# Carried states of a recurrent mixer on VectorE instead of GpSimd, with five neighbours at other places in the order

**Profiler page.** How to read it: one execution, slowest core, us unless ns; L and a number is a source line. 1 busy time by engine, 2 the same in 40 slices (tenths; PEclk the granted TensorE clock), 3 DMA queues, 4 the chain that set the end, 5 groups by cost and what they waited for, 6 DMA issues and landing times.

```text
span 1015.2 us, 38883 instructions
## 1 busy us (share of the span) xinstructions
PE 722.9 (71%) x16816; PEld 548.3 (54%) x16816; DVE 822.4 (81%) x1630; ACT 448.7 (44%) x613; POOL 445.4 (44%) x581
## 2 busy tenths in 40 slices
PE   3249557877678768786877777875887788735488
PEld 2236345656456556565656555654665566524456
DVE  5744986899968997899789987899689979996632
ACT  2174343726273536345453636453733545430232
POOL 3000663284435643374329442654437433943700
PEclk9578877999689978789779968997978978965589
DMA  5102200220021102210112002110211011010001
GB/s 188 47 18 88 91 0 26 68 67 28 6 89 47 44 7 74 65 46 6 44 51 68 27 24 71 47 44 7 91 47 46 6 45 43 5 30 3 4 3 42
DMA packets 19112, 44.52 MB, mean 44 GB/s; under 512 B 3072, under 2 KB 9360, under 8 KB 18800
## 3 DMA queue, kind: packets, MB, share of 16 engines
q1 hardware_dynamic: 18928, 41.82, 13.2%
HBM read 39.13 MB, written 2.49 MB: 41 GB/s over the span
## 4 chain that ended last, share of the span: by engine, by line
DVE 32%; PE 27%; issue 22%; ACT 8%; POOL 6%; DMA 0%; DVEq 0%; ACTq 0%; POOLq 0%
DVE ZS L1161 11%; PE ps L443 10%; DVE rec_t L1157 6%; DVE ps L1186 6%; PE ps L543 5%; PE ps L459 3%; ACT pd L774 3%; POOL rt_hi L1010 2%; POOL C L1000 2%; PE ps L520 2%; DVE AB L1186 2%; DVE E L1227 2%; PE ps L744 1%; ACT AB L776 1%; PE ps L733 1%
## 5 line engine op out<-in xcount | busy, mean ns | idle before, releaser
L443 PE MATMUL ps<-V,w_ring 128*128 128x256 f32 x1024 | 286.6, 434 | 44.6 <-ACT raw L828 19.1
L443 PEld LDWEIGHTS ps<-V,w_ring 128*128 128x128 f32 x1024 | 212.6, 216 | 93.7 <-issue 38.7
L818 ACT ACTIVATE sq<-ps 128x512 f32<-128x512 f32 x128 | 75.9, 596 | 185.7 <-PE ps L443 185.3
L1161 DVE TENSOR_TENSOR ZS<-ZS,rec_t 128x128 f32<-128x128 f32 x512 | 149.9, 331 | 0.0
L1157 DVE TENSOR_TENSOR rec_t<-AB,ZS 128x128 f32<-128x128 f32 x512 | 148.4, 328 | 0.3
L543 PE MATMUL ps<-C,raw 32*32 32x32 f32 x8192 | 101.6, 208 | 50.7 <-issue 36.2
L1000 POOL TENSOR_TENSOR C<-AB,raw 128x1024 f32<-128x1024 f32 x32 | 75.5, 2385 | 132.2 <-DVE AB L1186 132.2
L543 PEld LDWEIGHTS ps<-C,raw 32*32 32x32 f32 x8192 | 92.1, 120 | 71.8 <-issue 71.8
L1037 POOL TENSOR_TENSOR st_all<-hist,kin 128x128 f32<-128x128 f32 x64 | 70.2, 1097 | 110.3 <-ACT kin L873 105.9
L459 PE MATMUL ps<-sq,band 128*32 128x256 f32 x512 | 78.5, 434 | 27.3 <-ACT sq L818 27.3
L828 ACT ACTIVATE raw<-ps 128x512 f32<-128x512 f32 x128 | 75.2, 593 | 33.5 <-PE ps L543 31.0
(11 more groups left out here) (158 smaller groups left out, 1319.8 us busy)
## 6 DMA issues: line engine op xcount, KB each, us to landing
w_ring<-in_w_bc SPq DMA_DIRECT2D x64, 512.0 KB, 3.6
x_scratch<-raw SPq DMA_DIRECT2D x1, 1024.0 KB, 3.9
xt<-in_x SPq DMA_DIRECT2D x8, 128.0 KB, 2.1
out_y<-C SPq DMA_DIRECT2D x4, 256.0 KB, 2.3
x<-x_scratch SPq DMA_DIRECT2D x7, 128.0 KB, 3.4
coef<-in_sel SPq DMA_DIRECT2D x1, 512.0 KB, 5.1
w_conv<-in_conv_w SPq DMA_DIRECT2D x1, 512.0 KB, 4.4
w_ring<-in_w SPq DMA_DIRECT2D x2, 256.0 KB, 3.1
```

Of the source, the lines that this page charges most:

```text
L443: mm = pe.matmul(ps[:, 6 + u % 2, TB * i:TB * i + TB], weights[:, half, P * g4:P * g4 + P], V[:, half, :], start=(half == 0), stop=(half = ...
L818: act.activation(sq[:, u % 3, :], ps[:, 6 + u % 2, :], ACT.Square).then_inc(sq_ready, 1)
L1161: dve.tensor_tensor(two_ways(ZS, *new, r), two_ways(ZS, *old, r), rec_t[:, gh], op).then_inc(rec_a, 1)
```

**Old kernel.**

| what | value |
|---|---|
| time, median of 3 runs | 1014.93 us (1010.97 to 1016.95) |
| the profiled execution: time, span | 1017.04 us, 1015.2 us |
| mean granted clock of TensorE | 0.83 |
| busy: VectorE (DVE), TensorE (PE), ScalarE (ACT), GpSimd (POOL) | 822.4, 722.9, 448.7, 445.4 us |
| chain that ended last: DVE, PE, "issue", ACT, POOL | 32%, 27%, 22%, 8%, 6% |
| GpSimd's state additions L1037 and products L1042 | 70.2 us, 65.4 us |
| VectorE's recursion, L1157 and L1161 | 148.4 us, 149.9 us |

**Task.**

```python
proj = einsum('btd,od->bto', layernorm(x), W_in)          # gate, value_raw, dt and kd
value = silu(conv4(value_raw))
bc = einsum('bti,oi->bto', value, W_bc)                   # Bz, Bx, Cz, Cx for each head, 32 states each
bc = bc / (sqrt(sum(bc * bc, axis=-1)) + EPS)
def step(carry, inp):
    z, s = carry
    S = 1.0 / (1.0 + dt * k + dt * dt * A)
    z = S * (z - dt * A * s + dt * (Bz * u))
    s = s + dt * z + dt * (Bx * u)
    y = einsum('bhn,bhnd->bhd', Cz, z) + einsum('bhn,bhnd->bhd', Cx, s)
...
x = x + einsum('bti,oi->bto', (y + skip * value) * silu(gate), W_out)
x = x + ffn(layernorm(x))
```

**Change tried.**

`states` goes from GpSimd to VectorE, as 26 instructions (`state_step`), of which one stands after the multiplications and one after the additions of each half pair of the recursion, from the instruction number `ST_FIRST` on; the two components of a product or sum are one instruction. Those of the last block stand in a row behind the normalisation at the end. In blocks after the first, the reciprocal (`row_scales`) is hooked ahead of pair 2 instead of 4, the values (`turn_values`) ahead of pair 5 instead of 2, and the Newton step of the inverse products stands ahead of the shears. `mask_scores(b, 1)` stands two products and their operands later in `operands`, TensorE's last scale stands ahead of the last quarter of the scores, and in the first block the second half of `d_rows` has a PSUM bank pair of its own.

```diff
@@ GpSimd: states(b) removed; links(b) gets
+                pool.wait_ge(st_ready, 9 * b + 1)
@@ TensorE
-            def d_rows(b, gh):
+            def d_rows(b, gh, bank=6):
...
+                scale(b, 7)
                 scores(b, 0, 3)
...
-                scale(b, 7)
...
-            value(0, 5)
-            d_rows(0, 0)
+            d_rows(0, 0, 4)
+            pe.wait_ge(d_out, 1)
+            value(0)
@@ VectorE: coefficients(b, inverse_first)
+                if not inverse_first:
+                    shears()
                 dve.wait_ge(pi_ready, b + 1)
                 dve.tensor_tensor(bt[:, 1:], pd[:, 1:], pi[:, 1:], ALU.mult).then_inc(newton, 1)
                 dve.wait_ge(newton, 2 * b + 1)
                 dve.scalar_tensor_tensor(out=pi[:, 1:], in0=bt[:, 1:], scalar=2.0, in1=pi[:, 1:],
                                          op0=ALU.subtract, op1=ALU.mult, reverse0=True).then_inc(newton, 1)
+                if inverse_first:
+                    shears()
@@ VectorE: recursion(b, between, states), ST_FIRST = 14
                             dve.tensor_tensor(rec_t[:, gh], m, two_ways(ZS, *src, r), ALU.mult).then_inc(rec_m, 1)
+                        if states and ST_FIRST <= n < ST_FIRST + 26:
+                            state_step(b - 1, n - ST_FIRST)
                         for gh in range(2):
...
                             dve.tensor_tensor(two_ways(ZS, *new, r), two_ways(ZS, *old, r), rec_t[:, gh],
                                               op).then_inc(rec_a, 1)
+                        if states and ST_FIRST <= n + 1 < ST_FIRST + 26:
+                            state_step(b - 1, n + 1 - ST_FIRST)
...
+            def state_carried(b):
+                dve.wait_ge(st_ready, 9 * b + 1)
+                dve.wait_ge(psi_ready, 10 * b + 10)
+                dve.tensor_tensor(part[:, :, :].rearrange("p i k g d -> p i (k g) d"), carry_rows.unsqueeze(1).broadcast_to([P, 2, 2 * G, DH]),
+                                links_of(across, 0), ALU.mult).then_inc(st_step, 1)
+            def state_begun(b):
+                dve.wait_ge(st_step, 17 * b + 1)
+                dve.tensor_tensor(st[0][:, :], part[:, :, 0], part[:, :, 1], ALU.add).then_inc(st_ready, 1)
+            def state_entered(b, c):
+                if c == 0:
+                    dve.wait_ge(kin_ready, 2 * b + 2)
+                dve.wait_ge(st_ready, 9 * b + c + 2)
+                dve.tensor_tensor(st_t, st[c][:, :].rearrange("p k g d -> p (k g) d"),
+                                kin[:, c].rearrange("p k g d -> p (k g) d"), ALU.add).then_inc(st_step, 1)
+            def state_linked(b, c):
+                dve.wait_ge(st_step, 17 * b + 2 * c + 2)
+                dve.tensor_tensor(st_zs.rearrange("p i k g d -> p i (k g) d"), st_t.unsqueeze(1).broadcast_to([P, 2, 2 * G, DH]),
+                                links_of(across, c + 1) if c + 1 < CH else links_of(to_end, CH), ALU.mult).then_inc(st_step, 1)
+            def state_moved(b, c):
+                dve.wait_ge(st_step, 17 * b + 2 * c + 3)
+                dve.tensor_tensor(st[c + 1][:, :], st_zs[:, :, 0], st_zs[:, :, 1], ALU.add).then_inc(st_ready, 1)
@@ VectorE: block_steps
-                hooks = {2: turn_values, 4: lambda b: row_scales(b, 0)}
+                hooks = {2: lambda b: row_scales(b, 0), 5: turn_values} if before else {13: lambda b: row_scales(b, 0), 14: turn_values}
...
-                coefficients(b)
-                recursion(b, hooks)
+                coefficients(b, before)
+                recursion(b, hooks, before)
...
-                operands(b, 1, after_e=lambda: after_e(1), after_t=lambda: mask_scores(b, 1))
+                operands(b, 1, after_e=lambda: after_e(1), after_scale=lambda: mask_scores(b, 1))
...
             layernorm(0, EARLY, 0, 0)
+            for n in range(26):
+                state_step(NB - 1, n)
             mask_scores(NB - 1, 2)
```

More of the change, by code:

```diff
@@ L116, in mixer_kernel @@
         across = sb("across", [P, 2, 2, G, CH])
-        part = sb("part", [P, 2, 2, G, CH])
+        part = sb("part", [P, 2, 2, G, DH])
         E = sb("E", [P, 2, 2, HU])
@@ L134, in mixer_kernel @@
         raw_flat = raw[:, :, :, :].rearrange("p q h u -> p q (h u)")
-        st_t, st_z, st_s = (st_all[:, i].rearrange("p (k g d) -> p k g d", k=2, g=G) for i in range(3))
+        st_t = st_all[:, 0].rearrange("p (a d) -> p a d", d=DH)
+        st_zs = st_all[:, 1:3].rearrange("p i (k g d) -> p i k g d", k=2, g=G)
+        carry_rows = carry[:, :].rearrange("p k g d -> p (k g) d")
         st = [hist[:, c] for c in range(CH)] + [carry]
@@ L143, in mixer_kernel, with links_of @@
         VD = E[:, 1, 1, 0:HU // 2]
+        def links_of(x, c):
+            return x[:, :, :, :, c].rearrange("p i k g -> p i (k g)").unsqueeze(3).broadcast_to([P, 2, 2 * G, DH])
         def over_time(x):
@@ L268, in mixer_kernel @@
         RT = 4
+        ST_FIRST = 14
         UNITS = ((2, 0), (3, 0), (2, 1), (3, 1), (0, 0), (1, 0), (0, 1), (1, 1))
@@ L400, in d_rows @@
                         pe.wait_ge(v_ready, 2 * b + 2)
-                else:
+                elif bank == 6:
                     pe.wait_ge(d_out, 2 * b + 1)
@@ L404, in d_rows @@
                     g = 4 * gh + g4
-                    mm = pe.matmul(ps[:, 6 + g4 // 2, TB * (g4 % 2):TB * (g4 % 2) + TB],
+                    mm = pe.matmul(ps[:, bank + g4 // 2, TB * (g4 % 2):TB * (g4 % 2) + TB],
                                    coef[:, P * g:P * g + P], x4[:, :], start=True, stop=True)
@@ L758, in _, with d_copy @@
         def _(act):
-            def d_copy(b, gh):
+            def d_copy(b, gh, bank=6):
                 act.wait_ge(d_mm, 2 * b + 2 - gh)
@@ L763, in d_copy @@
                 act.activation(d_rows_of[:, HG * gh:HG * gh + HG, 1:].rearrange("p (g c) l -> p g l c", c=CH),
-                               over_time(psf[:, 3072:4096]), ACT.Copy).then_inc(d_out, 1)
+                               over_time(psf[:, 512 * bank:512 * bank + 1024]), ACT.Copy).then_inc(d_out, 1)
             def d_copies(b):
@@ L871, in inputs_moved @@
                 act.wait_ge(kin_mm, 2 * b + gh + 1)
-                act.wait_ge(st_ready, 18 * b + 1)
+                act.wait_ge(st_ready, 9 * b + 1)
                 act.activation(kin[:, :, :, 4 * gh:4 * gh + 4, :].rearrange("p c k g d -> p c k (g d)"),
@@ L876, in spread_states @@
             def spread_states(b, c):
-                act.wait_ge(st_ready, 18 * b + 2 * c + 9)
+                act.wait_ge(st_ready, 9 * b + c + 5)
                 if c or not isinstance(b, int) or b:
@@ L949, in _ @@
             d_copy(0, 1)
-            value(0, 5)
-            d_copy(0, 0)
+            d_copy(0, 0, 4)
+            value(0)
             act.wait_ge(x4_stored, 64)
@@ L1101, in _ @@
             with pool.Fori(1, NB) as b:
-                states(b - 1)
                 operand_sums(b)
-            states(NB - 1)
         @block.vector
@@ L1116, in running_products, with coefficients, shears @@
                                        ).then_inc(pd_ready, 1)
-            def coefficients(b):
-                dve.wait_ge(pd_turned, b + 1)
[L1120 to L1127, removed]
+            def coefficients(b, inverse_first):
+                def shears():
+                    dve.wait_ge(ec_pool, EP * b)
+                    for g in range(G):
+                        r = slice(CH * g, CH * g + CH)
+                        if g % 4 == 0:
+                            dve.wait_ge(dt_mm, 2 * b + 1 + g // 4)
+                        dve.scalar_tensor_tensor(out=alpha[:, :, r], in0=over_time(slot(g // 4))[:, g % 4],
+                                                 scalar=a_ch[:, g:g + 1], in1=pd[:, 0:L, r], op0=ALU.mult,
+                                                 op1=ALU.mult).then_inc(coef_used, 1)
+                dve.wait_ge(pd_turned, b + 1)
+                if not inverse_first:
+                    shears()
                 dve.wait_ge(pi_ready, b + 1)
@@ L1132, in coefficients, with recursion @@
                                          op0=ALU.subtract, op1=ALU.mult, reverse0=True).then_inc(newton, 1)
+                if inverse_first:
+                    shears()
                 dve.wait_ge(newton, 2 * b + 2)
                 for gh in range(2):
+                    dve.wait_ge(dt_mm, 2 * b + 1 + gh)
                     dve.tensor_tensor(steps(bt, gh, 1), over_time(slot(gh)), steps(pi, gh, 1),
                                       ALU.mult).then_inc(coef_used, 1)
-            def recursion(b, between):
+            def recursion(b, between, states):
                 dve.wait_ge(coef_used, 10 * b + 10)
@@ L1162, in recursion, with state_step @@
                                               op).then_inc(rec_a, 1)
+                        if states and ST_FIRST <= n + 1 < ST_FIRST + 26:
[21 more added lines that the diff above has]
+                dve.tensor_tensor(st[c + 1][:, :], st_zs[:, :, 0], st_zs[:, :, 1], ALU.add).then_inc(st_ready, 1)
```

(12 more changed lines are left out.)

**After the run.** The edit saved 3.8% of the run time.

| | before | after |
|---|---|---|
| time, median | 1014.76 us | 975.36 us |
| ratio, 95% interval | | 0.9615 (0.9583 to 0.9646) |
| the profiled execution: time, span | 1017.04 us, 1015.2 us | 974.13 us, 972.3 us |
| mean granted clock of TensorE | 0.83 | 0.865 |
| busy: VectorE, TensorE, ScalarE, GpSimd | 822.4, 722.9, 448.7, 445.4 us | 829.2, 717.9, 447.6, 280.7 us |

The kernel is 39.4 us faster; 989 us had been forecast. VectorE is busy 6.8 us longer, so the gain is waiting time, and the place of the waits tells where it lies. The mean granted clock of TensorE rose as well, from 0.83 to 0.865, but TensorE's busy time fell by only 5.0 us, and the clock does not order the times of the kernel before, of which one execution took 1013.61 us at 0.827 and another 1016.22 us at 0.844; no run holds the clock fixed, so a share of it in the gain is not excluded.

What follows compares the result with a forecast made beforehand. VectorE was taken to hold the path in middle blocks of 109.6 us; 10.5 less 5 less 2 gives 3.5 us a block, 25 us over seven, plus 1 or 2 us for the first block's bank: 989 us, range 970 to 1010.

Steps and rivals of the forecast that it cites:

- merely moving them is a loss of 2 us a block: Middle blocks: 26 new VectorE instructions cost 7 us, taking states off GpSimd returns about 5 us, a 2 us loss.
- ten slow groups of 0.5 us: VectorE's recursion: about ten of 32 groups take about 1.3 us instead of 0.81 us while GpSimd carries states.
- 3.5 us a block: Net gain per block from the new order: 10.5 less 5 less 2, giving 25 us over seven blocks.
- 10.5 forecast: Most that VectorE's waits can return per block: second mask 5.87 us, values 3.08 us, shears 1.54 us.
- some 4 us: New VectorE wait per block for ScalarE's inverse products, which can start only a little over 1 us earlier.
- About 1 us for the first row scale: New VectorE wait per block at the first row scale, about 1 us, set against the gain.
- 1 or 2 us: First block: gain given by its second PSUM bank.
- the wait of about 3 us that the forecast priced: VectorE's wait ahead of the values, 3.08 us, to be covered by other work put ahead of it.
- The rival: Inverse products, TensorE, chunk inputs set the period; waits return, states' 2 us a block remain: 1029 us; slower had chance 0.12.
- GpSimd rests: VectorE's recursion: the condition under which four muls and adds take 0.81 us, against about 1.3 us while GpSimd carries states.

**Why the prediction was right, and what it missed.**

**The main cause.** Two moves in the order of the work make the kernel faster, not the states' new engine. VectorE's second mask of the scores, which waited about 6 us for TensorE in seven of the eight blocks (5.39 to 6.42 us), now stands behind four more products of VectorE, with the scale that these products need put ahead of the last scores; and in the first block the values, ahead of which VectorE stood idle for 16.13 us, come twelve pairs of the recursion later, with the reciprocal one pair ahead of them. A kernel with these two moves alone and the states left on GpSimd ran at 0.9643 of before (0.9608 to 0.9678); the whole change ran at 0.9615 (0.9583 to 0.9646). Taken back one at a time, the mask and its scale cost 17 to 20 us, the first block's hooks 10 to 12 us.

**The states: "merely moving them is a loss of 2 us a block".** The direction held; the size and the reason did not. The forecast set 7 us of new instructions in a block against 5 us returned by a recursion that GpSimd no longer disturbs. The trace has 6.9 us on both sides: the recursion of a middle block fell from 33.5 to 26.6 us. The forecast counted ten slow groups of 0.5 us; the whole excess over 0.81 us a group (32 groups, 25.9 us) was 7.6 us. On VectorE's own time the move is even. With only the states moved the kernel took 1.0055 of before (1.0025 to 1.0086), about 5.6 us more, and with only the states put back on GpSimd it ran at 0.9578 (0.9522 to 0.9635), not told apart from the whole change. So the change named in the title pays nothing here, and by itself costs about half a per cent.

Half or more of that cost, as the profiled executions show it, lies where the forecast put nothing, with the last block's states. Behind the last scan the profiled execution is 3.1 us longer with the states alone moved (of 4.3 us in all) and 3.6 us shorter with the states alone put back (of 7.2 us). Part of this stands behind the second normalisation: there the 26 state instructions are a row of 9.6 us, where VectorE otherwise waits 5.50 us for the scores of the third mask, and the mask comes later (20.5 us behind the start of the normalisation against 18.1 us with the states on GpSimd):

```profile
913.18 0.42 DVE L1164 TENSOR_TENSOR part<-carry,across 128x256 f32<-128x256 f32 x1
...
922.82 1.22 DVE L1270 TENSOR_TENSOR E<-ps,causal 128x1024 f32<-128x1024 f32 x1
```

With the states on GpSimd, all else as after:

```profile
914.95 1.23 DVE L1292 TENSOR_TENSOR E<-ps,causal 128x1024 f32<-128x1024 f32 x1 [5.50 <-PE ps L548]
```

From the start of that normalisation to the end it is 1.8 us more with the states alone moved and 1.7 us less with them alone put back. The rest of the loss is not placed.

The Trainium skill says in "SBUF — State Buffer", section "Who interferes with whom", that a VectorE instruction with two SBUF inputs contends with a GpSimd instruction that reads SBUF. The trace agrees: 0.81 us a group of the recursion without GpSimd, 1.30 us while GpSimd carried the states. The Trainium skill also says in "GPSIMD Engine Reference", section "Engine selection", that elementwise work belongs on VectorE, GpSimd being about twice as slow with two inputs. By the price of an instruction that agrees: the state products take 0.48 us on average for 128x256 on VectorE and 0.53 us for 128x128 on GpSimd, there with the waiting that a GpSimd span holds. The time of this kernel did not follow the price: with the states alone moved it rose by half a per cent.

**The middle blocks: 3.5 us a block.** The six middle blocks became 3.6 us shorter on average (109.3 to 105.7 us) and the last 5.0 us. Two terms were nearly right: the waits for the masks, the values and the shears fell by 10.3 us (10.5 forecast), and the wait ahead of the Newton step rose to 4.4 us ("some 4 us"). That the sum hits is luck in the others. "About 1 us for the first row scale" did not show, and neither did the states' 2 us; in their place 2.4 us came ahead of the gated outputs and the residual, which also wait for TensorE and which the forecast did not have.

**The inverse products: a wait that sets nothing.** In the change the Newton step stands ahead of the shears, and the forecast took 4 us of waiting there into the sum. With the shears put first again, that wait went and the time stayed at 0.9607 of before (0.9556 to 0.9658): VectorE waited for TensorE for as long elsewhere. So the 3.5 us came out right with a term in it that is not a cost by itself: of the 10.3 us about 7 come back, in places where VectorE meets what TensorE delivers.

**The step that failed: the first block.** The forecast gave it "1 or 2 us" for the second PSUM bank and nothing for the first block's new hooks. The start of the first scan moved by 2.3 us; over all kernels it lies at 55.2 to 57.6 us with the bank and at 58.8 to 60.1 us without, about 3 us apart, so the bank's term was a little small. But the first block itself, from its scan to the next, became 14.2 us shorter. The diff shows the first block's hooks at pairs 13 and 14, and the waits of the kernel before show 16.13 us as the longest ahead of the values; the wait of about 3 us that the forecast priced is that of the middle blocks. With these hooks alone put back the first block took 99.9 us again, against 87.5 us. The 14.2 us that had no place in the sum are as large as the difference between 989 and 975 us.

**The rival** in which all waits return elsewhere and the states' cost remains (1029 us) was half right: waits for TensorE take back about two thirds of what the middle blocks had lost of them, not all, and the states' cost was smaller.

**What to carry to other kernels.**

Price the first and the last block of a pipelined loop by themselves: a wait that occurs once and is long shows in the "longest" of a wait's line and not in its mean, and here it was worth as much as a third of the gain. Where an engine waits in the middle of a run of its own independent work, move the waiting instruction behind that work, and the producer's small matmul ahead of its large one; here that was worth 17 to 20 us. But ask who sets the next wait, since in the middle blocks about two thirds of what was taken away came back. When work is moved to the busiest engine because it disturbs that engine where it is, put the price of the new instructions beside the disturbance: the two were equal here (6.9 us a block), and what lay outside this balance, in good part a row of state instructions in the last block, made the move a small loss.

**What the runs showed of the hardware that was not expected.**

While VectorE runs its recursion without a pause, a GpSimd instruction that reads SBUF can stand still. In the changed kernel GpSimd's timeline has one multiplication of 64x256 at 6.66 us, and it ends only when VectorE has left the recursion for the values and their transposition (404.45 to 406.15 us); after it the next two take 0.66 and 0.61 us. It is so in all seven blocks after the first: 6.65 or 6.66 us, with the end 0.5 to 0.6 us behind the start of the values.

```profile
398.35 6.66 POOL L1018 TENSOR_TENSOR rt_hi<-rt,one 64x256 bf16<-64x256 f32 x1 [18.43 <-DVE rt L1215]
405.08 0.66 POOL L1020 TENSOR_TENSOR rt<-rt,rt_hi 64x256 f32<-64x256 f32 x1
405.82 0.61 POOL L1022 TENSOR_TENSOR rt_mid<-rt,one 64x256 bf16<-64x256 f32 x1
```

While GpSimd goes on, VectorE is the slower for it. Its product of 128x256 takes 0.42 us ahead of the values and 0.89 us behind them:

```profile
402.90 0.42 DVE L1180 TENSOR_TENSOR st_all<-st_all,across 128x256 f32<-128x256 f32 x1
...
404.45 1.03 DVE L1204 TENSOR_TENSOR E<-V,ps 128x512 f32<-128x512 f32 x1
...
406.70 0.89 DVE L1180 TENSOR_TENSOR st_all<-st_all,across 128x256 f32<-128x256 f32 x1
```

The kernel before has the same: an addition of the states stands from 433.58 us on, until VectorE turns to the third mask at 439.93 us.

```profile
433.58 6.45 POOL L1037 TENSOR_TENSOR st_all<-hist,kin 128x128 f32<-128x128 f32 x1
```

So the groups of 0.81 us at 433.98 and 434.79 us, which the forecast read as "GpSimd rests", are groups in which GpSimd stood still with an instruction begun; the group at 421.41 us of the changed kernel, where GpSimd has nothing to do, takes 0.81 us too. The busy time of a GpSimd line can thus be mostly waiting. The blocks of the changed kernel also differ among themselves, from 102.9 to 107.8 us, from one scan to the next, with a mean granted clock of TensorE of 0.91 in the shortest and 0.85 in the longest; which of the two follows from the other was not tried.
